# A graph layer and an eight-head expert attention: narrower causal rows, and a last attention with four rows of probabilities and sixteen of head 6's output tiles beside it

## The chip, the cores and the metric

The kernel runs on one core of a Trainium2 chip. The metric is the device time of one execution in microseconds; of the kernel before there are three runs and one profiled execution. On the engines the text uses the profile's names: PE (TensorE) multiplies, ACT (ScalarE), DVE (VectorE) and POOL (GpSimd) work beside it, SP (SyncE) starts plain loads and stores.

## The reference, cut to what matters

```python
def _L0_ffn_ref(x, w_q, w_k, w_gate, value_experts, output_experts):   # B=1, N=1250, D=1024, 8 heads of 64, 8 experts
    q = (x @ w_q)...; k = (x @ w_k)...
    gates = jax.nn.sigmoid(x @ w_gate)
    sel = jnp.argmax(gates, axis=-1)                  # one expert for each token and head
    gm = one_hot(sel, EXPERTS) * gates
    values = jnp.einsum('bhne,ehdk,bnd->bhnk', gm, value_experts, x)
    sim = jnp.einsum('bhid,bhjd->bhij', q * SCALE, k)
    sim = jnp.where(causal_mask, jnp.finfo(sim.dtype).min, sim)   # causal_mask: above the diagonal
    attn = jax.nn.softmax(sim, axis=-1)
    out = jnp.einsum('bhij,bhjk->bhik', attn, values)
    out = jnp.einsum('bhne,ehkd,bhnk->bhnd', gm, output_experts, out)
    return out.sum(axis=1)

x = x + _L0_gnn_ref(_layernorm(x), edge_index, L0_gnn_W, L0_gnn_b)   # 40000 edges, 1250 nodes
x = x + _L0_ffn_ref(_layernorm(x)[None], ...)[0]
```

## The kernel before, in words

Tokens stand in ten tiles of 128 rows (`TILES`, `P`). The first third of the time is the graph layer, which the change leaves alone but for the making of a smaller mask constant at its start. Then come eight heads. Every product with weights is made from a high and a low part in a float32 kind that the profile shows as fp32r: three matmuls (`three`, L690 to L694) for one product, or two where one side has one part only.

**An attention** goes row by row, one row i of 128 queries for each token tile. `sim_row` (L1474) multiplies the row's queries with the keys of the first `w` tokens, in pieces of up to 512 columns, high part (L1490) and low part (L1491), into PSUM banks 2 to 4, and adds the causal mask with a bf16 matmul (L1494). `w` is `(i // 2 + 1) * 2 * P`: 256, 256, 512, 512, up to 1280, so an even row has 128 columns more than causality needs. DVE takes the row's maximum (`row_max`, L2033), ACT the exponential with its sum (`exps`, L1074), DVE scales it (`row_norm`, L2052). The next `sim_row` waits for the exponential of this one, as the banks are the same. Two rows are a pair q, held in `prob[:, i % 2]`. When a pair is complete, `attend_step` (L1241) turns it: step k makes four PE transposes (L1275) into one of two banks, ACT copies the high part (`pT_hi`, L1083), DVE the low part (`pT_lo`, L2058), and two steps later four matmuls of 256 columns (L1267, L1268) multiply them with the values. Pair q has q+1 such blocks and q+3 steps.

**Heads 0 to 6** run their attention inside the value product of the next head (`values_and_attention`, L1587): PE's program has ten value tiles of eight products each, and the attention's steps lie between the products, in an order written out by hand.

**Outputs** of a head go by expert: the rows are scattered to DRAM sorted by expert (`scatter_rows`, L889, ten indirect DMAs from POOL), loaded back by SP (`load_sorted`, L760), turned in groups of four tiles (`s_group`, L1524, through bank 4, `s_hi_part` L1168 and `s_lo_part` L2119), and multiplied with the tile's expert in 17 output tiles (`y_tile`, L1527, `CAP` = 17): four matmuls of 512 columns, two for each half. ACT copies the left half from PSUM (L1175), DVE the right one (L2126), and POOL adds the tile to the result in DRAM with an indirect DMA (`scatter_y`, L914). Seven tile buffers go round (`Y_LAST`), and their count starts again at each head.

**The last attention** (head 7) has no value product to lie in. Head 5's 17 output tiles and head 6's first 8 (`BESIDE`) are put beside it, by the table `units`: three in each of the rows 1 to 5, two in each of the rows 6 to 10. They all use banks 0 and 1 (`y_bank`), so each half of a tile waits on PE for the copy of the same half of the tile before it. In an even row ACT copies the pair's `pT_hi` blocks and the tiles first and comes to the row's exponential last; in an odd row, which has no steps, the exponential is first. One or two chunks of output weights are split after the rows 1, 2 and 4 to 7 (`chunks_at_last`; ACT and DVE, two halves each). After row 9 `turn_rows_part` (L1507) folds head 7's first eight token tiles, through banks 0 and 1; POOL scatters them ahead of head 6's tile 6. After row 10 the last two are folded and scattered, PE makes head 6's tiles 8 to 16, and then head 7's 17.

POOL's order at the end, where `BESIDE` is 8:

```python
for j in range(CAP):
    if j == BESIDE - 2:
        scatter_rows(HEADS - 1, 0)
    if j == BESIDE:
        scatter_rows(HEADS - 1, 1)
    scatter_y(HEADS - 2, j)
take_ids(HEADS - 1)
```

Of the kernel before, what the change touches and what calls it, by code (L numbers as in the profile page):

```python
# [32 lines left out]
P = 128  # L33
# [55 lines left out]
LAST_SLOTS = RING  # L89
# [5 lines left out]
BESIDE = 8  # L95
# [100 lines left out]
def build(nc, x, src, dst, gnn_w, gnn_b, w_q, w_k, w_gate, value_experts, output_experts, out):  # L196
    with ExitStack() as ctx:
# [36 lines left out]
        causal = r.put("causal", [P, 2, 2 * P], BF16)  # L234
# [108 lines left out]
        far_lo = at("far_lo", 4 * HALF * LAST_SLOTS, [P, FAR_SLOTS, HALF], F32R)  # L343
        r = Region(2 * 4 * HALF * LAST_SLOTS)
# [4 lines left out]
        y_far = r.put("y_far", [P, D], F32)  # L349
# [313 lines left out]
        units = {1: [(first, j) for j in range(0, 3)], 2: [(first, j) for j in range(3, 6)],  # L663
                 3: [(first, j) for j in range(6, 9)], 4: [(first, j) for j in range(9, 12)],
                 5: [(first, j) for j in range(12, 15)], 6: [(first, j) for j in range(15, CAP)],
                 **{7 + i: [(second, 2 * i), (second, 2 * i + 1)] for i in range(4)}}
        groups_after = {1: (first, 1), 2: (first, 2), 3: (first, 3), 4: (first, 4), 6: (second, 0), 7: (second, 1)}
        chunks_at_last = {1: ("O", second, 4, 6), 2: ("O", second, 6, 8),
                          **{4 + i: ("O", second + 1, i, i + 1) for i in range(4)}}
# [122 lines left out]
        def _(pool):  # L792
# [10 lines left out]
            pool.memset(causal[:, :, :], 0.0).then_inc(consts, 1)  # L803
# [4 lines left out]
            for i in range(2):  # L808

                pool.affine_select(out=causal[:, i, :], in_=causal[:, i, :], compare_op=ALU.is_ge, fill=NEG,  # L810
                                   base=P * i, pattern=[[-1, 2 * P]], channel_multiplier=1).then_inc(consts, 1)
            pool.wait_ge(consts, 12)
# [129 lines left out]
        def _(act):  # L942
# [124 lines left out]
            def exps(g, i, w):  # L1067
                n = 10 * g + i
                act.wait_ge(neg_done, n + 1)

                wait(act, pT_pe, 15 * g + (i // 2) * (i // 2 + 1) // 2)
                if i == 1 and 2 <= g < HEADS - 1:
                    sums_sent(act, g - 2, (0, 1))
                act.activation(prob[:, i % 2, 0:w], bank[:, 2:5, :].rearrange("p b c -> p (b c)")[:, 0:w], ACT.Exp,  # L1074
                               bias=rowstat[:, 0, i % 2:i % 2 + 1], scale=SCALE,
                               accum_out=rowstat[:, 1, i % 2:i % 2 + 1]).then_inc(exp_done, 1)
# [18 lines left out]
            def attention(g, beside):  # L1095

                for i in range(TILES + 1):
                    ready = due(g, i)
                    if ready:
                        pT_hi_parts(*ready)  # L1100
                    if i < TILES:
                        exps(g, i, (i // 2 + 1) * 2 * P)
                    if ready:
                        o_part(*ready)
                    if i == 0 and g:
                        rows_part(g - 1, 5)
                    if i in beside:
                        split_hi(act, *beside[i])

            def last_attention(g):  # L1110

                for i in range(TILES + 1):
                    ready = due(g, i)
                    mine = units.get(i, [])
                    steps = ready[1] + 1 if ready else 0
                    if not steps and i < TILES:
                        exps(g, i, (i // 2 + 1) * 2 * P)
                    for k in range(max(steps, len(mine))):
                        if k < steps:
                            pT_hi_part(*ready, k)  # L1120
                        if k < len(mine):
                            y_part(*mine[k])
                        if k == steps - 1 and i < TILES:
                            exps(g, i, (i // 2 + 1) * 2 * P)
                    if i in groups_after:
                        s_hi_part(*groups_after[i])
                    if ready:
                        o_part(*ready)
# [48 lines left out]
            def output(h, beside={}, begin=0):  # L1177

                for j in range(begin, CAP):
# [27 lines left out]
            s_hi_part(HEADS - 2, BESIDE // JOBS)  # L1207
            output(HEADS - 2, {BESIDE + i: ("O", HEADS - 1, 4 + i, 5 + i) for i in range(4)}, BESIDE)
# [5 lines left out]
        def _(pe):  # L1214
# [26 lines left out]
            def attend_step(ready, k):  # L1241
# [13 lines left out]
                if 2 <= k <= q + 2:  # L1255
# [9 lines left out]
                    for jj in range(2):  # L1265
                        u = 2 * j + jj
                        pe.matmul(o, vv[:, u, :], pT_hi[:, nj % 2, cols(jj, 2 * P)], start=u == 0, stop=False)  # L1267
                        last = pe.matmul(o, vv[:, u, :], pT_lo[:, nj % 2, cols(jj, 2 * P)], start=False,  # L1268
                                         stop=u == 2 * q + 1)
                    last.then_inc(pv_pe, 1)  # L1270
                if k <= q:
                    wait(pe, pT_lo_done, n - 1)
                    for jj in range(2):
                        for i in range(2):
                            last = pe.transpose(bank[:, 5 + n % 2, (2 * jj + i) * P:(2 * jj + i + 1) * P],  # L1275
                                                prob[:, i, cols(2 * k + jj)], ident[:, :])
# [72 lines left out]
            pe.wait_ge(consts, 12)  # L1349
# [124 lines left out]
            def sim_row(g, i):  # L1474
                n = 10 * g + i
                w = (i // 2 + 1) * 2 * P
# [9 lines left out]
                for c in range(0, w, HALF):  # L1486
# [5 lines left out]
                    if e == w:  # L1492
                        edge = bank[:, 2 + c // HALF, e - c - 2 * P:e - c]
                        last = pe.matmul(edge, ident_b[:, :], causal[:, i % 2, :], start=False, stop=True,  # L1494
# [32 lines left out]
            def y_tile(g, j, place):  # L1527
# [9 lines left out]
                if g == HEADS - 2 and j == BESIDE - 2:  # L1537
# [3 lines left out]
                if g == HEADS - 2 and j == BESIDE + 1:  # L1541
# [14 lines left out]
            def output(g, first, before={}, after={}, begin=0):  # L1556

                now_at = first
                for j in range(begin, CAP):
# [84 lines left out]
            for i in range(1, TILES + 1):  # L1644
                if i == 8:
                    pe.wait_ge(s_lo_done, WORDS * (HEADS - 2) + 2)
# [3 lines left out]
                for k in range(QUADS + 2):  # L1650
                    attend_step(due(HEADS - 1, i), k)
                    if k < len(mine):
                        of, j = mine[k]
                        y_tile(of, j, at_of[of, j // JOBS][j % JOBS])
                if i in groups_after:
                    at_of[groups_after[i]] = places(*groups_after[i])
                    s_group(*groups_after[i])
                if i == TILES - 1:
                    pe.wait_ge(y_act, CAP * (HEADS - 2) + BESIDE - 2)
# [5 lines left out]
            pe.wait_ge(exp_done, 10 * HEADS)  # L1665
            second_at = places(HEADS - 2, BESIDE // JOBS)
            s_group(HEADS - 2, BESIDE // JOBS)
            output(HEADS - 2, second_at, begin=BESIDE)
# [6 lines left out]
        def _(dve):  # L1675
# [131 lines left out]
            dve.wait_ge(consts, 12)  # L1807
# [232 lines left out]
            def row_norm(g, i, w):  # L2040
# [11 lines left out]
                dve.tensor_scalar(prob[:, i % 2, 0:w], prob[:, i % 2, 0:w], rowstat[:, 3, one], None,  # L2052
# [8 lines left out]
            def attention(g, beside):  # L2061

                for i in range(TILES + 1):
                    w = (i // 2 + 1) * 2 * P
# [15 lines left out]
            def last_attention(g):  # L2080

                for i in range(TILES + 1):
                    ready = due(g, i)
                    mine = units.get(i, [])
                    steps = ready[1] + 1 if ready else 0
                    w = (i // 2 + 1) * 2 * P
                    if i < TILES:
                        row_max(g, i, w)
                    for k in range(max(steps + 1, len(mine))):
                        if k < steps:  # L2090
                            pT_lo_part(*ready, k)
# [30 lines left out]
            def y_part(g, j):  # L2122

                dve.wait_ge(y_pe[1], CAP * g + j + 1)
# [3 lines left out]
            def output(h, beside={}, begin=0):  # L2128

                for j in range(begin, CAP):  # L2130
# [43 lines left out]
            s_lo_part(HEADS - 2, BESIDE // JOBS)  # L2174
            output(HEADS - 2, {BESIDE + i: ("O", HEADS - 1, 4 + i, 5 + i) for i in range(4)}, BESIDE)
# [24 lines left out]
```

## Time and profile before

| | |
|---|---|
| Median of three runs | 1457.77 us (1455.02 to 1462.01) |
| Profiled execution, its own time | 1456.64 us |
| Its span, first to last instruction | 1454.8 us |
| Mean granted clock of PE | 0.959 of full |
| PE busy | 1286.7 us (88%) |
| DVE, ACT, POOL busy | 985.3, 627.6, 440.5 us |

Times inside the profile are counted from the span's start. Heads 0 to 6's attentions lie between about 465 and 1283 us, the last attention between 1283 and 1384 us, and the rest is the output of heads 6 and 7. Two rows of a timeline that begin one after the other give the distance of two instructions; the duration beside each is longer, since matmuls overlap.

### The profile page before, as it was taken

How to read it: one execution, taken by the hardware profiler on the slowest of the kernel's cores; microseconds unless marked ns; L12 is line 12 of the kernel's file. 1: busy time of each engine (PE TensorE's matmuls, PEld its weight loads, DVE VectorE, ACT ScalarE, POOL GpSimd, SP SyncE). 2: the span in 40 equal slices, each digit the busy share in tenths (PEclk: the TensorE clock that was granted, in tenths of full speed). 3: DMA queues.
4: the chain of work that ended last, by engine and by line, in shares of the span. 5: the costliest groups of instructions: out<-in, count | busy, mean ns of one | idle time of the engine just before them, and what ended most of it. 6: DMA issues, size and time to landing. Idle time of an engine off the chain costs nothing.

```text
span 1454.8 us, 24112 instructions
## 1 busy us (share of the span) xinstructions
PE 1286.7 (88%) x8180; PEld 1106.5 (76%) x8180; DVE 985.3 (68%) x1929; ACT 627.6 (43%) x1171; POOL 440.5 (30%) x528
## 2 busy tenths in 40 slices
PE   5678897998899999999999999999999999967764
PEld 4446575787699998997998898899799889944643
DVE  7676886877457654776676686587667667766543
ACT  4667786312311222434443444443434444445442
POOL 4355575000000001106303601620630360055466
PEclk9899999999999999999999999999999999989787
DMA  7000200232704002318415722831841572047468
GB/s 241 1 1 8 53 2 22 81 116 81 226 40 121 16 1 48 105 29 153 126 37 103 142 71 46 157 106 30 149 130 37 93 139 84 24 97 163 76 130 138
DMA packets 127279, 124.43 MB, mean 86 GB/s; under 512 B 99479, under 2 KB 99479, under 8 KB 125111
## 3 DMA queue, kind: packets, MB, share of 16 engines
q1 hardware_dynamic: 105015, 76.56, 18.1%
q0 software_dynamic: 22144, 46.32, 18.0%
q8 instruction: 70, 1.15, 0.3%
q14 instruction: 50, 0.41, 0.1%
HBM read 62.43 MB, written 90.69 MB: 105 GB/s over the span
## 4 chain that ended last, share of the span: by engine, by line
PE 60%; DVE 13%; issue 4%; DMA 3%; ACT 2%; POOL 0%; POOLq 0%; DVEq 0%; ACTq 0%; SPq 0%
PE bank L692 12%; PE bank L693 12%; PE bank L694 12%; PE bank L1393 5%; PE bank L1553 4%; PE bank L1554 3%; DVE rowstat L2033 2%; PE bank L1267 2%; PE bank L1490 2%; DMA out_dram<-y_own,tok 2%; PE bank L1491 2%; DVE pT_lo L2058 2%; PE bank L1268 1%; PE bank L1275 1%; DVE picked L2006 1%
## 5 line engine op out<-in xcount | busy, mean ns | idle before, releaser
L692 PE MATMUL bank<-ring_hi,xT_hi 128*128 128x256 f32 (+1 forms) x1440 | 453.2, 315 | 5.1 <-DVE y_own L2126 4.1
L694 PE MATMUL bank<-ring_hi,xT_lo 128*128 128x256 f32 (+1 forms) x1440 | 430.1, 299 | 0.0
L693 PE MATMUL bank<-ring_lo,xT_hi 128*128 128x256 f32 (+1 forms) x1440 | 429.9, 299 | 0.0
L692 PEld LDWEIGHTS bank<-ring_hi,xT_hi 128*128 128x128 f32 x1440 | 279.8, 194 | 16.3 <-issue 9.2
L694 PEld LDWEIGHTS bank<-ring_hi,xT_lo 128*128 128x128 f32 x1440 | 278.8, 194 | 7.3
L693 PEld LDWEIGHTS bank<-ring_lo,xT_hi 128*128 128x128 f32 x1440 | 279.7, 194 | 3.7
L1083 ACT ACTIVATE pT_hi<-bank 128x512 fp32r<-128x512 f32 x120 | 71.7, 598 | 189.7 <-PE bank L1275 189.7
L914 POOL DMA_INDIRECT out_dram<-y_prob,tok x30 | 46.8, 1558 | 318.7 <-ACT y_prob L1175 310.0
L1074 ACT ACTIVATE prob<-bank,rowstat 128x256 f32<-128x256 f32 (+4 forms) x80 | 72.1, 901 | 145.7 <-DVE rowstat L2037 145.3
L914 POOL DMA_INDIRECT out_dram<-y_own,tok x72 | 113.7, 1580 | 56.4 <-DVE y_own L2126 20.4
L2033 DVE TENSOR_REDUCE rowstat<-bank 128x1 f32<-128x256 f32 (+4 forms) x80 | 76.4, 955 | 76.3 <-PE bank L1494 75.5
L2058 DVE TENSOR_TENSOR pT_lo<-bank,pT_hi 128x512 fp32r<-128x512 f32 x120 | 80.5, 686 | 41.6 <-ACT pT_hi L1083 41.2
L1762 DVE TENSOR_SCALAR onehot<-iota,now,key_offset 128x320 bf16<-128x320 f16 x320 | 98.3, 371 | 8.1 <-issue 5.7
L882 POOL COPY o_rows<-ids 128x10 int32<-128x10 int32 (+2 forms) x9 | 2.4, 265 | 306.8 <-ACT o_rows L1155 306.8
L889 POOL DMA_INDIRECT o_dram<-o_rows,row_at x80 | 81.7, 1021 | 24.7 <-issue 21.6
L2126 DVE COPY y_own<-bank 128x512 f32<-128x512 f32 x72 | 49.7, 690 | 57.8 <-PE bank L1554 44.1
L846 POOL TENSOR_SCALAR dyn<-iota,pool_src 128x128 bf16<-128x128 f16 x92 | 59.8, 659 | 89.3 <-PE bank L1334 87.4
L1267 PE MATMUL bank<-pT_hi,vv 128*128 128x256 f32 x240 | 68.2, 305 | 20.2 <-DVE pT_lo L2058 19.7
L1312 PE MATMUL bank<-onehot 128*128 128x320 bf16 x320 | 63.2, 309 | 25.4 <-DVE onehot L1762 12.1
L589 DVE TENSOR_TENSOR ring_lo<-raw,ring_hi 128x512 fp32r<-128x512 f32 x89 | 58.7, 689 | 37.5 <-ACT ring_hi L574 37.5
L692 PE MATMUL bank<-xT_hi,ring_hi 128*128 128x512 f32 (+3 forms) x216 | 78.6, 364 | 4.0 <-DVE ring_lo L589 4.0
L574 ACT ACTIVATE ring_hi<-raw 128x512 fp32r<-128x512 f32 x97 | 57.2, 624 | 56.6 <-DMA raw<-L_ffn_value_experts_dram 54.9
(250 smaller groups left out, 2736.2 us busy)
## 6 DMA issues: line engine op xcount, KB each, us to landing
raw<-L_ffn_value_experts_dram SPq DMA_DIRECT2D x128, 128.0 KB, 2.8
raw<-_ffn_output_experts_dram SPq DMA_DIRECT2D x128, 128.0 KB, 2.8
o_dram<-o_sorted SPq DMA_DIRECT2D x8, 1096.5 KB, 7.2
o_sorted<-o_dram SPq DMA_DIRECT2D x7, 1096.5 KB, 5.6
h<-in_x_dram SPq DMA_DIRECT2D x9, 512.0 KB, 5.6
xres<-in_x_dram SPq DMA_DIRECT2D x9, 512.0 KB, 3.3
out_dram<-xres SPq DMA_DIRECT2D x9, 512.0 KB, 2.6
raw<-in_L_gnn_W_dram SPq DMA_DIRECT2D x16, 256.0 KB, 4.4
```

The lines of the kernel that those rows point to most:

```text
L692: return [pe.matmul(acc_ap, w_hi, m_hi_ap, start=start, stop=False), pe.matmul(acc_ap, w_hi, m_lo_ap, start=False, stop=False), pe.matmul( ...
L693: pe.matmul(acc_ap, w_hi, m_lo_ap, start=False, stop=False),
L694: pe.matmul(acc_ap, w_lo, m_hi_ap, start=False, stop=stop)]
L889: pool.indirect_dma_start(o_dram[h][:, :], bass.IndirectOffsetOnAxis(ap=row_at[:, t, h:h + 1], axis=0), rows_of(h)[:, t, :], None).then_in ...
L914: pool.indirect_dma_start(out[:, :], bass.IndirectOffsetOnAxis(ap=tok[:, h % 2, j:j + 1], axis=0), y_tile_of(h, j)[:, :], None, bounds_che ...
L1074: act.activation(prob[:, i % 2, 0:w], bank[:, 2:5, :].rearrange("p b c -> p (b c)")[:, 0:w], ACT.Exp, bias=rowstat[:, 0, i % 2:i % 2 + 1], ...
L1083: act.activation(pT_hi[:, n % 2, :], bank[:, 5 + n % 2, :], ACT.Copy).then_inc(pT_hi_done, 1)
L1267: pe.matmul(o, vv[:, u, :], pT_hi[:, nj % 2, cols(jj, 2 * P)], start=u == 0, stop=False)
L1393: last = pe.matmul(bank[:, 2 * (t % 2) + n, :], a[:, t % 2, u, :], of[:, u, cols(n, HALF)], start=(begin and u == 0), stop=(end and u == T ...
L1762: return dve.tensor_scalar(to, iota[:, :], of, key_offset[:, b:b + 1], ALU.subtract, ALU.is_equal)
L2033: dve.tensor_reduce(rowstat[:, 2, i % 2:i % 2 + 1], bank[:, 2:5, :].rearrange("p b c -> p (b c)")[:, 0:w], AX_X, ALU.max).then_inc(max_don ...
L2058: dve.tensor_tensor(pT_lo[:, n % 2, :], bank[:, 5 + n % 2, :], pT_hi[:, n % 2, :], ALU.subtract).then_inc(pT_lo_done, 1)
```

## The change

1. **Causal width.** In all eight attentions a row is `(i + 1) * P` columns wide. Mask and mask matmul are 128 columns. Of a pair's last block, whose second key tile is hidden from the pair's first row, three tiles are turned and not four, and its two matmuls with the second key tile are 128 columns wide.
2. **Four rows.** The last attention keeps four rows of probabilities (rows with i % 4 of 2 and 3 in new buffers), so ACT takes every row's exponential first. `DUE` spreads the steps over the rows by hand.
3. **Tiles.** `BESIDE` is 16: head 6's tiles 0 to 15 lie beside the last attention, only tile 16 after it. Rows 1 to 10 have 3, 3, 4, 4, 3, 3, 4, 3, 2 and 4 tiles. POOL scatters head 7's first eight rows ahead of head 6's tile 12, and its last two ahead of tile 16. The last four weight chunks are split after tile 16.
4. **Copies.** Of the tiles beside the attention ACT copies both halves where j % 3 is 1 (11 of 33).
5. Buffers are moved to make room (`y_far`, the last weight slots).

```diff
+BESIDE = CAP - 1
-        causal = r.put("causal", [P, 2, 2 * P], BF16)
+        causal = r.put("causal", [P, P], BF16)
+        def act_copies_both(h, j):
+            return is_beside(h, j) and j % 3 == 1
+        def prob_of(g, i, of):
+            if g == HEADS - 1 and i % 4 >= 2:
+                return prob_last[i % 4 - 2][:, of]
+            return prob[:, i % 2, of]
-        units = {1: [(first, j) for j in range(0, 3)], 2: [(first, j) for j in range(3, 6)],
...
+        counts = {1: (3, 0), 2: (3, 0), 3: (4, 0), 4: (4, 0), 5: (3, 0), 6: (0, 3), 7: (0, 4), 8: (0, 3), 9: (0, 2), 10: (0, 4)}
+        groups_after = {1: (first, 1), 2: (first, 2), 3: (first, 3), 4: (first, 4), 5: (second, 0), 6: (second, 1),
+                        7: (second, 2), 9: (second, 3), 10: (second, 4)}
+        DUE = {2: [(0, 0), (0, 1)], 3: [(0, 2)], 4: [(1, 0), (1, 1)], 5: [(1, 2), (1, 3)], 6: [(2, 0), (2, 1), (2, 2)],
+               7: [(2, 3), (2, 4)], 8: [(3, 0), (3, 1), (3, 2)], 9: [(3, 3), (3, 4), (3, 5)], 10: [(4, k) for k in range(7)]}
...
 # POOL
-                if j == BESIDE - 2:
+                if j == BESIDE - 4:
                     scatter_rows(HEADS - 1, 0)
 # ACT, last_attention
-                    if not steps and i < TILES:
-                        exps(g, i, (i // 2 + 1) * 2 * P)
+                    if i < TILES:
+                        exps(g, i, (i + 1) * P)
 # ACT, y_part
+                if act_copies_both(g, j):
+                    act.wait_ge(y_pe[1], CAP * g + j + 1)
+                    act.activation(y_tile_of(g, j)[:, HALF:D], bank[:, y_bank(g, j) + 1, :], ACT.Copy).then_inc(y_dve, 1)
...
-            s_hi_part(HEADS - 2, BESIDE // JOBS)
-            output(HEADS - 2, {BESIDE + i: ("O", HEADS - 1, 4 + i, 5 + i) for i in range(4)}, BESIDE)
+            y_part(HEADS - 2, BESIDE)
+            split_hi(act, "O", HEADS - 1, 4)
 # PE, attend_step
-                        pe.matmul(o, vv[:, u, :], pT_hi[:, nj % 2, cols(jj, 2 * P)], start=u == 0, stop=False)
+                        half = P * (u == 2 * q + 1)
+                        of = slice(half, 2 * P)
+                        where = slice(jj * 2 * P + half, (jj + 1) * 2 * P)
+                        pe.matmul(o[:, of], vv[:, u, :], pT_hi[:, nj % 2, where], start=u == 0, stop=False,
+                                  skip_group_check=u == 2 * q + 1)
...
-                        for i in range(2):
+                        for i in range(k == q and jj == 1, 2):
 # PE, sim_row
-                w = (i // 2 + 1) * 2 * P
+                w = (i + 1) * P
 # DVE, last_attention
-                        if k == steps and i < TILES:
-                            row_norm(g, i, w)
+                        if k == 1 and i < TILES:
+                            row_norm(g, i, (i + 1) * P)
```

## Rows read from the trace of the kernel before

**Rows 1.** Windows: start:end, length, busy PE, PEld, DVE, ACT, POOL; clock, DMA, GB/s

```profile
570.00:1283.00 713.00, 681.48 (x4840) 625.89 (x4839) 497.12 (x844) 306.45 (x534) 199.60 (x157) 0.99 0.42 92
1283.00:1372.00 89.00, 61.52 (x258) 44.43 (x259) 57.11 (x107) 43.27 (x81) 47.30 (x35) 0.83 0.62 120
1372.00:1415.00 43.00, 27.65 (x113) 19.89 (x112) 19.31 (x30) 19.09 (x34) 28.30 (x24) 0.82 0.63 124
```

**Rows 2.** Waits of PE, 570 to 1283 us: in total, times, longest

```profile
PE bank L1267 <- DVE pT_lo L2058: 14.3, 30, 0.7
```

**Rows 3.** Timeline of PE inside head 6's attention: start, duration, instruction

```profile
1201.06 0.40 PE L1491 MATMUL bank<-kl_st,q_st 128*128 128x512 f32 x1
1201.29 0.28 PE L1490 MATMUL bank<-kh_st,q_st 128*128 128x256 f32 x1
...
1201.53 0.28 PE L1494 MATMUL bank<-causal,ident_b 128*128 128x256 bf16 x1
1201.65 0.60 PE L1275 MATMUL bank<-ident,prob 128*128 128x128 f32 x4
1202.00 0.36 PE L692 MATMUL bank<-ring_hi,xT_hi 128*128 128x256 f32 x1
```

**Rows 4.** Timeline of PE: the fold of head 5's twenty half tiles

```profile
1182.92 2.34 PE L1507 MATMUL bank<-fold,oT 128*128 128x64 f32 x20
```

**Rows 5.** Lines L1267 and L1275, weight loads: ns min, median, max

```profile
L1267 PEld LDWEIGHTS bank<-pT_hi,vv x240: 186/188/330, 478.0 to 1383.3; 128*128 128x128 f32 x120
L1275 PEld LDWEIGHTS bank<-ident,prob x480: 138/141/337, 475.8 to 1381.3; 128*128 128x128 f32 x160
```

**Rows 6.** Timeline of DVE, last attention: row maxima of two widths

```profile
1324.63 0.95 DVE L2033 TENSOR_REDUCE rowstat<-bank 128x1 f32<-128x768 f32 x1
...
1333.42 1.21 DVE L2033 TENSOR_REDUCE rowstat<-bank 128x1 f32<-128x1024 f32 x1
```

**Rows 7.** Timeline of PE, last attention: row 4, row 5, the fold after row 9

```profile
1316.23 0.48 PE L1553 MATMUL bank<-ring_hi,last_s_hi 128*128 x1
1317.83 0.49 PE L1553 MATMUL bank<-ring_hi,last_s_hi 128*128 x1
...
1327.51 0.79 PE L1553 MATMUL bank<-ring_hi,last_s_hi 128*128 x1 [3.96 <-ACT y_ring_lo L1175]
1329.59 0.79 PE L1553 MATMUL bank<-ring_hi,last_s_hi 128*128 x1
...
1368.16 3.52 PE L1507 MATMUL bank<-fold,oT 128*128 128x64 f32 x16 [0.22 <-ACT y_ring_lo L1175]
```

**Rows 8.** Timeline of POOL from the fold to the last tile

```profile
1373.28 1.01 POOL L889 DMA_INDIRECT o_dram<-o_rows,row_at  x1 [0.28 <-POOL o_rows L882]
...
1383.45 1.61 POOL L914 DMA_INDIRECT out_dram<-y_far,tok  x1 [0.30 <-issue]
...
1388.71 0.99 POOL L889 DMA_INDIRECT o_dram<-o_rows,row_at  x1 [0.30 <-issue]
1391.04 1.59 POOL L914 DMA_INDIRECT out_dram<-y_own,tok  x1 [1.34 <-DVE y_own L2126]
...
1415.31 1.57 POOL L914 DMA_INDIRECT out_dram<-y_own,tok  x1 [5.19 <-ACT y_own L1175]
...
1445.01 1.55 POOL L914 DMA_INDIRECT out_dram<-y_own,tok  x1 [0.30 <-issue]
```

**Rows 9.** Timeline of SP, and the DMA issues: head 7's sorted rows

```profile
1391.27 0.33 SPq L760 DMA_DIRECT2D sorted_last<-o_dram  x1
...
sorted_last<-o_dram SPq DMA_DIRECT2D x1, 1096.5 KB, 5.9
```

**Rows 10.** Timeline of PE: the second fold, a group of four turned, its first tile

```profile
1384.36 0.63 PE L1507 MATMUL bank<-fold,oT 128*128 128x64 f32 x4 [0.56 <-ACT oT L1093]
1385.04 0.79 PE L1524 MATMUL bank<-ident,o_sorted 128*128 128x128 f32 x4
1387.38 0.79 PE L1553 MATMUL bank<-far_hi,last_s_hi 128*128 x1 [1.55 <-DVE last_s_lo L2119]
```

More of the change, by code:

```diff
@@ L1112, in last_attention @@
                 for i in range(TILES + 1):
-                    ready = due(g, i)
                     mine = units.get(i, [])
-                    steps = ready[1] + 1 if ready else 0
-                    if not steps and i < TILES:
[L1117 to L1120, printed above, removed]
+                    steps = DUE.get(i, [])
+                    if i < TILES:
+                        exps(g, i, (i + 1) * P)
+                    for k in range(max(len(steps), len(mine))):
+                        if k < len(steps):
+                            q, j = steps[k]
+                            if j <= q:
+                                pT_hi_part(g, q, j)
+                            if j == q + 2:
+                                o_part(g, q)
                         if k < len(mine):
                             y_part(*mine[k])
-                        if k == steps - 1 and i < TILES:
-                            exps(g, i, (i // 2 + 1) * 2 * P)
                     if i in groups_after:
                         s_hi_part(*groups_after[i])
-                    if ready:
-                        o_part(*ready)
                     if i == TILES - 1:
@@ L1175, in y_part, with output @@
                 act.activation(y_tile_of(g, j)[:, 0:HALF], bank[:, y_bank(g, j), :], ACT.Copy).then_inc(y_act, 1)
-            def output(h, beside={}, begin=0):
-                for j in range(begin, CAP):
+                if act_copies_both(g, j):
+                    act.wait_ge(y_pe[1], CAP * g + j + 1)
+                    act.activation(y_tile_of(g, j)[:, HALF:D], bank[:, y_bank(g, j) + 1, :], ACT.Copy).then_inc(y_dve, 1)
+            def output(h, beside={}):
+                for j in range(CAP):
                     y_part(h, j)
@@ L1266, in attend_step @@
                         u = 2 * j + jj
-                        pe.matmul(o, vv[:, u, :], pT_hi[:, nj % 2, cols(jj, 2 * P)], start=u == 0, stop=False)
-                        last = pe.matmul(o, vv[:, u, :], pT_lo[:, nj % 2, cols(jj, 2 * P)], start=False,
-                                         stop=u == 2 * q + 1)
+                        half = P * (u == 2 * q + 1)
[3 more added lines that the diff above has]
+                                  skip_group_check=u == 2 * q + 1)
+                        last = pe.matmul(o[:, of], vv[:, u, :], pT_lo[:, nj % 2, where], start=False, stop=u >= 2 * q,
+                                         skip_group_check=u == 2 * q + 1)
                     last.then_inc(pv_pe, 1)
@@ L1492, in sim_row @@
                     if e == w:
-                        edge = bank[:, 2 + c // HALF, e - c - 2 * P:e - c]
-                        last = pe.matmul(edge, ident_b[:, :], causal[:, i % 2, :], start=False, stop=True,
+                        edge = bank[:, 2 + c // HALF, e - c - P:e - c]
+                        last = pe.matmul(edge, ident_b[:, :], causal[:, :], start=False, stop=True,
                                          skip_group_check=True)
@@ L1554, in y_tile, with output @@
                     pe.matmul(bank[:, b + i, :], low[:, G % 2, j % JOBS, :], of, start=False, stop=True).then_inc(y_pe[i], 1)
-            def output(g, first, before={}, after={}, begin=0):
+            def output(g, first, before={}, after={}):
                 now_at = first
-                for j in range(begin, CAP):
+                for j in range(CAP):
                     if j in before:
@@ L1649, in _ @@
                 mine = units.get(i, [])
-                for k in range(QUADS + 2):
-                    attend_step(due(HEADS - 1, i), k)
+                steps = DUE.get(i, [])
+                for k in range(max(len(steps), len(mine))):
+                    if k < len(steps):
+                        attend_step((HEADS - 1, steps[k][0]), steps[k][1])
                     if k < len(mine):
@@ L1664, in _ @@
             turn_rows_part(HEADS - 1, 1, 8, TILES)
[L1665 to L1668, printed above, removed]
+            y_tile(HEADS - 2, BESIDE, at_of[HEADS - 2, BESIDE // JOBS][BESIDE % JOBS])
             third_at = places(HEADS - 1, 0)
@@ L2082, in last_attention @@
                 for i in range(TILES + 1):
-                    ready = due(g, i)
                     mine = units.get(i, [])
-                    steps = ready[1] + 1 if ready else 0
-                    w = (i // 2 + 1) * 2 * P
+                    steps = DUE.get(i, [])
                     if i < TILES:
[L2088 to L2091, printed above, removed]
+                        row_max(g, i, (i + 1) * P)
+                    for k in range(max(len(steps), len(mine), 2)):
+                        if k < len(steps) and steps[k][1] <= steps[k][0]:
+                            pT_lo_part(g, *steps[k])
                         if k < len(mine):
                             y_part(*mine[k])
-                        if k == steps and i < TILES:
-                            row_norm(g, i, w)
+                        if k == 1 and i < TILES:
+                            row_norm(g, i, (i + 1) * P)
                     if i in groups_after:
@@ L2126, in y_part, with output @@
                 dve.tensor_copy(y_tile_of(g, j)[:, HALF:D], bank[:, y_bank(g, j) + 1, :]).then_inc(y_dve, 1)
-            def output(h, beside={}, begin=0):
-                for j in range(begin, CAP):
+            def output(h, beside={}):
+                for j in range(CAP):
                     y_part(h, j)
@@ L2173, in _ @@
             last_attention(HEADS - 1)
-            s_lo_part(HEADS - 2, BESIDE // JOBS)
-            output(HEADS - 2, {BESIDE + i: ("O", HEADS - 1, 4 + i, 5 + i) for i in range(4)}, BESIDE)
+            y_part(HEADS - 2, BESIDE)
+            split_lo(dve, "O", HEADS - 1, 4)
             s_lo_part(HEADS - 1, 0)
```

61 lines of the change are left out of this document (34 added, 27 removed).

## The prediction

> **What bounds the kernel now.** I read the windows by stage first, then PE's waits, then the timelines. In heads 1 to 6 PE is busy for 681.5 of 713 us at a granted clock of 0.99, DVE for 497 [rows 1]; PE's only large wait there is for `pT_lo`, 14.3 us in 30 pieces [rows 2]. So from 570 to 1283 us a nanosecond taken from PE is a nanosecond of the kernel, nearly. Behind 1283 us that ends: PE is busy for 61.5 of 89 us at 0.83 of the clock, then 27.7 of the next 43 [rows 1]. There the time is set by chains. In the last attention a row goes PE, DVE maximum, ACT exponential, and ACT comes to a tile's copy only then, so PE sits: 3.96 us in row 5 before the second tile [rows 7]. From 1415.31 us on POOL sets the pace: head 7's 17 tiles begin there over 29.7 us (to 1445.01), 1.856 for each of sixteen distances, and the span ends 9.8 us after the last begins [rows 8]. Before that stands POOL's idle piece of 5.19 us, in which head 7's first tile waits for a buffer that head 6's last tiles still hold [rows 8]. So two questions: what PE gains in heads 0 to 6, and when POOL can begin head 7.
>
> **Part 1, heads 0 to 6: what the narrow rows take from PE.** Distances come from [rows 3], at full clock: a 512-column fp32r matmul 1201.06 to 1201.29, 0.23 us; 256 columns 0.12; the mask 0.12; four transposes 0.35, so 0.088 each. For each head:
> - Scores. Rows 2 and 6 have pieces of 384 columns for 512, two matmuls each: halfway between 0.23 and 0.12 is 0.175, so 4 x 0.055 = 0.22 us. Rows 0, 4 and 8 have 6 matmuls of 128 columns for 256: see below.
> - Mask. Ten matmuls of 128 columns for 256. At the slope of the fp32r pieces (0.11 us for 256 columns) one is worth 0.055, so 0.55; no less than 0.32, were it not to fall below a transpose's 0.088. I take 0.5.
> - Transposes. Five less, 5 x 0.088 = 0.44.
> - Values. Ten matmuls of 128 columns for 256: see below.
> - The wait for `pT_lo`. It hangs on DVE, behind the row maximum, and it falls in even rows. There the maximum is 128 columns shorter: (1.21 - 0.95)/2 = 0.13 us [rows 6]. With 30 waits in some seven heads, four a head, that is up to 0.5; the PE work dropped between the maximum and the wait lengthens the wait again, so I take 0.3, between 0 and 0.5.
>
> The 16 fp32r matmuls of 128 columns are the unknown: the trace has none under 256. From below: a transpose, as many columns of as many bytes, 0.088, a gain of 0.03 each. From above: the only matmuls of f32 under 256 columns that are no transposes, the fold, 20 x 64 columns in 2.17 us without the tail of the last (2.34 less 0.17), 0.109 for 64 [rows 4], so 0.218 for 128: a loss of 0.10 each. Nearest is the 256-column matmul itself, the same kind and the same weights: its weight load is 188 ns where a transpose's is 141 [rows 5], and 0.088 x 188/141 = 0.117, so the load would hold the distance where it is. I take no change, 0.
>
> The fold's row shows 64 columns in 109 ns, 1.7 ns a column, where an fp32r matmul has 0.46 [rows 3, 4]. The Trainium skill ("FP8 and Floating Point Precision", on the precisions of the array) says that true FP32 takes four passes through the array; by that rule the trace agrees, as 4 x 64 columns at 2.4 GHz are 107 ns. The Trainium skill's "TensorE: Matmul & The Clock Gate" (Terms) has the transpose mode four times faster for FP32; by that the transpose is no fair price for a multiply, and the sum would lose its lower end.
>
> Sum: 0.22 + 0.5 + 0.44 + 0.3 = 1.46 us a head, seven heads, **10.2 us gained**. With 0.088 for a narrow one, 16 x 0.03 x 7 = 3.4 more, 13.6. With 0.218, 16 x 0.10 x 7 = 11.2 less, a loss of 1.0. The narrower exponential and scaling lie beside PE and are worth nothing here; were PE not the bound, DVE's 497 of 713 us would leave the same order.
>
> **Part 2, the last attention to the fold.** The fold ends at 1371.68 us [rows 7]. Up to it the new table has 29 tiles for 23. A tile more costs what lies between two tiles in a row: 1.60 us at full clock (1316.23 to 1317.83), 2.08 at half (1327.51 to 1329.59) [rows 7]. I take 1.6, since fuller rows should hold the clock: 6 x 1.6 = 9.6 us, at most 12.5. Even rows lose an overlap: ACT now stands at the exponential before it frees bank 0, as it does in odd rows. The odd-row piece is 3.96 us [rows 7], 1.4 of it in row 5 DVE's work on a chunk that rows 2, 4 and 8 meet differently; for rows 2, 4, 6 and 8 I take 1.8 each, 7 us (0 to 16). Against it the steps: half of them move into odd rows, where PE sits anyway. In rows 3, 5, 7 and 9 stand eight steps, of which those ahead of the sitting cost nothing: some 5 us less (3 to 8). A shorter maximum in four even rows, 0.13 each [rows 6], and as an estimate as much again for the exponential, 1 us less. ACT's second copies are 0.6 us for DVE's 0.69 and change little; behind them on ACT is the next `pT_hi`, and cover for 11 x 0.6 us is ACT's idle half (43 busy of 89 us [rows 1]); without that cover it would be 6.6 us. Sum: 9.6 + 7 - 5 - 1 = **10.6 us later**, the fold at about 1382.3, before part 1 is taken off.
>
> **Part 3, from the fold to head 7's first tile on POOL.** Before: 1371.68 to 1415.31, 43.6 us. After, POOL is the chain: from the fold's end to the first row scatter 1.6, eight of them to 1383.45, 10.2; then four tiles of head 6 stand ahead of the last two row scatters where two stood, 4 x 1.86 = 7.4; those two with their ids, 2.5 (from 1383.45 + 2 x 1.86 to 1389.70) [rows 8]; to SP's load 1.6, its landing 5.9 [rows 9]; four turned and split, 2.3 [rows 10]; tile, copy and start on POOL 3.7 (1387.38 to 1391.04, head 6's tile 8) [rows 8, 10]. Sum 35.2. That is **8.4 us earlier** relative to the fold. Row 10, with two tiles more, hides behind POOL: in the kernel before the second fold comes 12.7 us after the first ended [rows 7, 10], with two tiles more some 16, and POOL comes to the last rows at 19.2. The weight splits of about 5 us that follow tile 16 hide in the 5.9 us load. The tail from POOL's first to the end stays 39.5 us.
>
> **Sum.** -10.2 + 10.6 - 8.4 = -8.0 us. From the profiled execution's 1456.64 (1.84 above its span, which I leave as it is) that is 1448.6; the median of the runs stands 1.1 above it, so 1449.8. Rounding and the smaller mask at the start (POOL has three instructions where it had four) pull a little down: **1449 us**.
>
> **Rivals.**
> - **Narrow matmuls cost as the fold does** (0.218). For it: the only row of f32 under 256 columns. Against: the fold's operands are f32, these fp32r. Part 1 is then +1.0, and the sum +3.2: 1461 us. This is the other side; it decides from a price of 0.19 on (8.0 us over 112 matmuls is 0.071 above 0.118).
> - **The last attention slips further**: the even rows sit as long as the odd ones (16 us instead of 7) while the clock stays at 0.83. Then part 2 is some 19, and the sum near +0.4: 1458.
> - **The fuller last attention holds PE at full clock.** The windows show 0.83 there and single rows at 1.00 [rows 1, 7]; at full clock a tile's four matmuls take 4 x 0.23 = 0.92 us [rows 3], at half twice that. If half of the 23 tiles gain 0.7, part 2 falls by 8: 1441.
> - That nothing moves as tiles only change places cannot be: part 1 stands apart from it.
>
> **How the numbers follow.** Forecast 0.40, the fold's price 0.22, the slip 0.18, the clock 0.20. About 0.5% (7.3 us) is what a measurement can tell from no change, so faster means under 1450.5. Of the forecast's share 0.27 falls there, of the clock's 0.20, of the slip's 0.02: 0.49. Of slower (over 1465) the fold's price gives 0.09, the slip 0.04: 0.13. The rest, 0.38, is within. The range goes from the clock's case with a cheap narrow matmul, 1438, to the fold's price with some of the slip, 1465.
>
> **What would show it.** In heads 1 to 6 the narrow L1490, L1267 and L1268 rows: distance 0.12, 0.09 or 0.22; the stretch from head to head (some 120 us) shorter by 1.5. PE's waits for `pT_lo` under 14. The fold's end against 1371.68 less part 1; POOL with no gap between the row scatters and tiles 12 to 15; POOL idle for about 15 us before head 7; PE's clock in the last attention. Wrong I am if POOL is not the chain after the fold, or if narrow matmuls cost over 0.19.

## The result and the profile after

The changed kernel took 1451.94 us (median of 7 runs, 1448.68 to 1454.17), the kernel before beside it 1459.31 us (7 runs); the ratio is 0.9958, with a 95% interval of 0.9944 to 0.9972. That is 6.1 us faster by the ratio (4.1 to 8.2); the two medians themselves lie 7.4 us apart. Forecast were 1449 us and -8.0 us, with 0.49 for faster by over 0.5% and 0.38 for within it; the measured 0.42% is within it. The profiled execution took 1451.94 us with a span of 1450.2 us, 4.6 us under the span before.

Four marks cut both spans: the ids of head 6's rows on POOL (the last attention has begun), the ids of head 7's first eight rows (the fold behind row 9 is done), head 7's first output tile on POOL, and the last tile. The timeline of POOL in the changed kernel (start, duration, instruction):

```profile
1275.43 0.20 POOL L898 COPY o_rows<-ids 128x10 int32<-128x10 int32 x1 [75.11 <-ACT o_rows L1171]
...
1376.57 0.20 POOL L898 COPY o_rows<-ids 128x8 int32<-128x8 int32 x1 [1.36 <-ACT o_rows L1171]
...
1393.10 1.84 POOL L930 DMA_INDIRECT out_dram<-y_own,tok  x1 [0.30 <-issue]
1394.38 0.76 POOL L898 COPY o_rows<-ids 128x2 int32<-128x2 int32 x1
1395.42 1.14 POOL L905 DMA_INDIRECT o_dram<-o_rows,row_at  x1 [0.28 <-POOL o_rows L898]
1396.87 0.99 POOL L905 DMA_INDIRECT o_dram<-o_rows,row_at  x1 [0.30 <-issue]
...
1404.34 0.21 POOL L916 COPY tok<-sorted_last 128x17 int32<-128x17 int32 x1 [4.58 <-DMA sorted_last<-o_dram]
1410.73 1.57 POOL L930 DMA_INDIRECT out_dram<-y_own,tok  x1 [6.19 <-DVE y_own L2150]
...
1440.95 1.54 POOL L930 DMA_INDIRECT out_dram<-y_own,tok  x1 [0.31 <-issue]
```

The same marks in the timeline of POOL before, of which [rows 8] have the last two:

```profile
1283.74 0.20 POOL L882 COPY o_rows<-ids 128x10 int32<-128x10 int32 x1 [76.34 <-ACT o_rows L1155]
...
1372.80 0.20 POOL L882 COPY o_rows<-ids 128x8 int32<-128x8 int32 x1 [1.76 <-ACT o_rows L1155]
```

| Stretch, us | before | after | difference | forecast |
|---|---|---|---|---|
| Start to the last attention | 1283.74 | 1275.43 | -8.31 | -10.2 |
| Last attention, to the ids behind the fold | 89.06 | 101.14 | +12.08 | +10.6 |
| From there to head 7's first tile | 42.51 | 34.16 | -8.35 | -8.4 |
| Head 7's tiles and the end | 39.49 | 39.47 | 0.0 | 0 |

The windows of the changed kernel, the first two and the third to be set beside [rows 1] (window, length, busy PE, PEld, DVE, ACT, POOL, clock, DMA share, GB/s):

```profile
562.00:1275.00 713.00, 678.34 (x4848) 624.75 (x4846) 496.18 (x850) 308.01 (x539) 198.60 (x157) 0.99 0.42 92
1275.00:1376.00 101.00, 70.63 (x287) 50.32 (x287) 54.16 (x104) 52.05 (x99) 56.92 (x41) 0.78 0.67 126
1376.00:1411.00 35.00, 16.31 (x75) 12.59 (x76) 13.59 (x21) 14.51 (x27) 19.15 (x19) 0.67 0.40 95
```

PE in the last attention is now busy for 70.6 of 101 us, 70% where it was 69%, and its clock is 0.78 where it was 0.83: more work beside it, but the row is longer too, so it is no fuller. Nor is the lower clock the longer table's: narrow_alone below, with the old table, has 0.77 between the same two marks. Behind the fold the clock is 0.67.

PE's timeline inside head 6's attention shows the narrow matmuls, to be set beside [rows 3]:

```profile
1193.54 0.40 PE L1513 MATMUL bank<-kh_st,q_st 128*128 128x512 f32 x1
1193.78 0.40 PE L1514 MATMUL bank<-kl_st,q_st 128*128 128x512 f32 x1
1194.01 0.22 PE L1513 MATMUL bank<-kh_st,q_st 128*128 128x128 f32 x1
1194.07 0.27 PE L1514 MATMUL bank<-kl_st,q_st 128*128 128x128 f32 x1
1194.19 0.23 PE L1517 MATMUL bank<-causal,ident_b 128*128 128x128 bf16 x1
1194.25 0.61 PE L1298 MATMUL bank<-ident,prob 128*128 128x128 f32 x4
```

A narrow fp32r matmul has a distance of 0.06 us as the first of a pair and 0.12 as the second, the mask 0.06: the three take 0.24 us where three wide ones took 0.36 [rows 3]. So a narrow fp32r one costs 0.09 on the average, the cheap end of the range (a transpose's 0.088), and nothing like the fold's 0.218.

This mask stands ahead of transposes, as three of a head's ten do. The other seven stand ahead of a value product, and there the narrow mask gains nothing. The timeline of PE at one such row, first before, then changed:

```profile
1194.96 0.28 PE L1494 MATMUL bank<-causal,ident_b 128*128 128x256 bf16 x1
1195.00 0.37 PE L692 MATMUL bank<-ring_hi,xT_hi 128*128 128x256 f32 x1
1195.20 0.28 PE L693 MATMUL bank<-ring_lo,xT_hi 128*128 128x256 f32 x1
```

```profile
1187.68 0.23 PE L1517 MATMUL bank<-causal,ident_b 128*128 128x128 bf16 x1
1187.71 0.36 PE L710 MATMUL bank<-ring_hi,xT_hi 128*128 128x256 f32 x1
1187.92 0.28 PE L711 MATMUL bank<-ring_lo,xT_hi 128*128 128x256 f32 x1
```

From the mask to the second matmul of the product it is 0.24 us either way.

PE's waits for `pT_lo` did not shrink; they are fewer and longer (the waits of PE in the changed kernel between 560 and 1283 us, beside [rows 2]):

```profile
PE bank L1289 <- DVE pT_lo L2082: 14.6, 24, 0.8
```

### The profile page after: what moved, and what is told of

Same layout as the page of the kernel before. It is cut to its first block, busy times and chain, and to the rows that moved or that the text cites. A ratio compares the mean times of both kernels' runs of the same rounds, so it can differ in the third digit from the quotient of the medians.

```text
span 1450.2 us, 24012 instructions
## 1 busy us (share of the span) xinstructions
PE 1274.4 (88%) x8139; PEld 1096.8 (76%) x8140; DVE 969.9 (67%) x1918; ACT 628.9 (43%) x1182; POOL 439.7 (30%) x527
## 4 chain that ended last, share of the span: by engine, by line
PE 58%; DVE 13%; issue 5%; ACT 3%; DMA 2%; POOL 1%; POOLq 0%; DVEq 0%; ACTq 0%; SPq 0%
PE bank L710 12%; PE bank L711 11%; PE bank L712 11%; PE bank L1416 5%; PE bank L1576 4%; PE bank L1577 4%; DVE rowstat L2057 2%; PE bank L1289 2%; DVE picked L2030 2%; PE bank L1513 2%; PE bank L1514 2%; PE bank L1291 1%; DVE pT_lo L2082 1%; PE bank L1298 1%; PE bank L1530 1%
## 5 line engine op out<-in xcount | busy, mean ns | idle before, releaser
L1091 ACT ACTIVATE prob<-bank,rowstat 128x128 f32<-128x128 f32 (+4 forms) x80 | 67.8, 847 | 149.5 <-DVE rowstat L2061 148.9
L2057 DVE TENSOR_REDUCE rowstat<-bank 128x1 f32<-128x128 f32 (+4 forms) x80 | 71.0, 888 | 70.5 <-PE bank L1517 70.2
L2150 DVE COPY y_own<-bank 128x512 f32<-128x512 f32 x67 | 46.2, 689 | 53.5 <-PE bank L1577 47.3
L1289 PE MATMUL bank<-pT_hi,vv 128*128 128x256 f32 x240 | 64.7, 291 | 18.6 <-DVE pT_lo L2082 18.0
## 6 DMA issues: line engine op xcount, KB each, us to landing
o_dram<-o_sorted SPq DMA_DIRECT2D x8, 1096.5 KB, 7.1
o_sorted<-o_dram SPq DMA_DIRECT2D x7, 1096.5 KB, 5.5
```

The lines of the kernel that those rows point to most:

```text
L1091: act.activation(prob_of(g, i, slice(0, w)), bank[:, 2:5, :].rearrange("p b c -> p (b c)")[:, 0:w], ACT.Exp, bias=rowstat[:, 0, i % 2:i % ...
L1289: pe.matmul(o[:, of], vv[:, u, :], pT_hi[:, nj % 2, where], start=u == 0, stop=False, skip_group_check=u == 2 * q + 1)
L2057: dve.tensor_reduce(rowstat[:, 2, i % 2:i % 2 + 1], bank[:, 2:5, :].rearrange("p b c -> p (b c)")[:, 0:w], AX_X, ALU.max).then_inc(max_don ...
```

## The experiments

All kernels below were timed in five rounds beside the kernel before, whose medians lay between 1456.28 and 1457.28 us. Two theories stood against each other at first. Mine: part 1 (narrow rows) is the gain, and the new last attention with its sixteen tiles is a loss of a few microseconds. The rival: the new end is a gain as well, or all of it.

**narrow_alone.** The kernel before with part 1 of the change and nothing else:

```diff
-                w = (i // 2 + 1) * 2 * P
+                w = (i + 1) * P
...
-                        for i in range(2):
+                        for i in range(k == q and jj == 1, 2):
```

> Part 1 alone in the kernel before: narrow rows in all eight attentions, the last attention's tables and tail as they were. Theory (heads 0 to 6 gain some 7 us because PE bounds them; parts 2 and 3 cancel up to +4): this kernel is 7 to 8 us faster than the one before, 1451 to 1452, so as fast as the changed kernel or a little faster, and its fold row of head 6 stands 7 us ahead of the one before. Rival (the gain is the new last attention's): at most 2 us faster than before.

Measured: 1445.15 us, ratio 0.9924 (0.9907 to 0.9940), 11 us faster than before, more than was expected, and faster than the changed kernel. Its fold of head 6 stands at 1265.80 us for 1277.87, 12.1 ahead where 7 were expected. Its last attention lasts 88.65 us between the marks, the next stretch 42.77: both as in the kernel before. The rival falls: part 1 alone is more than the whole change.

**wide_new_end.** The reverse: the changed kernel with the old widths (mask and buffers with them).

```diff
-                w = (i + 1) * P
+                w = (i // 2 + 1) * 2 * P
-        prob_last = [r.put("prob_2", [P, 7 * P], F32), r.put("prob_3", [P, 8 * P], F32)]
+        prob_last = [r.put("prob_2", [P, 8 * P], F32), r.put("prob_3", [P, 8 * P], F32)]
```

> The changed kernel with the old widths everywhere: parts 2 to 4 of the change without part 1. Theory: the last attention gives 12 us away and the chain behind it takes 8 back, so this kernel is 2 to 5 us slower than the one before. Rival (the new last attention is a gain of its own): 2 to 5 us faster than the one before.

Measured: 1462.09 us, ratio 1.0036 (1.0023 to 1.0049), 5 us slower than before. Between the marks 104.48 and 34.00 us: 15.4 given away, 8.5 taken back. So parts 2 to 4 together cost 5 us, and from this side part 1 is worth 11 to 12.

**turns_values and scores_mask** divide part 1: the first has three transposes and narrow value matmuls, the second narrow scores, mask, maximum, exponential and scaling. In scores_mask the hidden key tile of a pair's last block is still turned and multiplied, and holds old numbers instead of zeros; its output is not the layer's, and only its time is used.

```diff
 # turns_values, in attend_step
+                        half = P * (u == 2 * q + 1)
...
 # scores_mask, in sim_row, row_max, exps, row_norm
+                w = (i + 1) * P
```

> The kernel before with only the attention steps made narrow: three transposes for four in a pair's last block and 128 columns for 256 in its last two value matmuls; scores and mask keep their old widths. Theory (part 1 is PE work at the price of its rows: five transposes of 0.088 us and ten narrow matmuls saving 0.03 each, less what PE's waits for pT_lo take back): 0.4 to 0.7 us a head, 3 to 5 us faster than the kernel before, the rest of part 1 being the scores and the mask. Rival (the waits for pT_lo give it all back, since the chain through DVE is as long as it was): within 1 us of before.

> The kernel before with only scores, mask, row maximum, exponential and scaling made narrow; transposes and value matmuls as before. Theory (additive prices in heads that PE bounds, 121.37 us from fold to fold before, 120.11 with all of part 1, 120.94 with turns and values alone): a distance of 120.5 to 120.6 in an undisturbed head, and 5 to 6 us faster than before. Rival (the parts overlap, one hides the other): a distance under 120.3 or over 120.9.

What tells them apart from noise is the distance of two folds, which is one head of the steady part. The timeline of PE in three kernels, first turns_values, then scores_mask, then narrow_alone:

```profile
1056.10 2.34 PE L1511 MATMUL bank<-fold,oT 128*128 128x64 f32 x20
1177.06 2.34 PE L1511 MATMUL bank<-fold,oT 128*128 128x64 f32 x20
```

```profile
1053.32 2.34 PE L1505 MATMUL bank<-fold,oT 128*128 128x64 f32 x20
1173.91 2.34 PE L1505 MATMUL bank<-fold,oT 128*128 128x64 f32 x20
```

```profile
1052.05 2.34 PE L1509 MATMUL bank<-fold,oT 128*128 128x64 f32 x20
1172.12 2.34 PE L1509 MATMUL bank<-fold,oT 128*128 128x64 f32 x20
```

The same line in the kernel before, two folds of an undisturbed head:

```profile
815.87 2.34 PE L1507 MATMUL bank<-fold,oT 128*128 128x64 f32 x20
937.24 2.34 PE L1507 MATMUL bank<-fold,oT 128*128 128x64 f32 x20
```

That is 121.37 us a head before, 120.96 with turns and values narrow (-0.41), 120.59 with scores and mask (-0.78), 120.07 with all (-1.30): nearly the sum, 1.19. Of the totals turns_values has 1450.56 us, ratio 0.9956 (0.9942 to 0.9971), and scores_mask 1446.02 us, 0.9930 (0.9908 to 0.9952), 6 and 10 us. The heads explain 3 and 5 of these, and 9 of narrow_alone's 11. In the profiles the rest is clock, which differs from one profile to the next. Before, the head behind the first fold takes 124.31 us (570.17 to 694.48) and two later ones 122.84 at 0.99 of the clock; narrow_alone has 121.0 there and one later head of 121.58. Of the 12.1 us by which its last attention begins earlier, some 9 are so the narrow rows and some 3 the clock; turns_values and scores_mask gain some 4 that way. Whether the medians of the timed runs hold the same share was not tried.

PE's waits for `pT_lo` in such a head show what the narrow parts do to them: 2.4 us before, 2.6 in turns_values, where only work between the maximum and the wait is dropped, 2.2 in scores_mask, where the maximum is shorter, and 2.5 in the changed kernel.

**four_rows_25.** To divide the last attention's loss: narrow_alone with part 2's order (four rows, every exponential first, the steps spread by `DUE`), but 25 tiles beside it and 9 behind. The buffers are moved as in the change (part 5).

```diff
-                    if not steps and i < TILES:
-                        exps(g, i, (i + 1) * P)
+                    if i < TILES:
+                        exps(g, i, (i + 1) * P)
```

> The kernel narrow_alone with part 2's order only: four rows of probabilities, every exponential first on ACT, the steps spread as the change spreads them, but still 25 tiles beside the attention and 9 behind it. Theory (putting the exponential first in even rows costs more than the spread steps give back): from the ids of head 6 to those of head 7's first rows 90 to 92 us where narrow_alone has 88.7, so 1 to 3 us slower than narrow_alone; the other 10 us of the changed kernel's slip are its six more tiles. Rival (the order is a gain, and the tiles alone cost the 12 us): 2 us or more faster than narrow_alone.

Measured: 1447.49 us, ratio 0.9932 (0.9917 to 0.9947), and 91.83 us between the marks: 3.2 more than narrow_alone. That is one profile of the new order; the old order with narrow rows and the same 25 tiles has 88.65, 89.43 and 88.45 in three (narrow_alone and narrow_copies). The order is so probably a small loss of its own, but it is not shown: the totals have overlapping intervals, and rows_at_14 below lasts 103.81 us between the marks although it is the changed kernel up to the fold. The changed kernel's 101.14 and 100.52 us (below) leave 9 us for its six more tiles up to the fold, 1.5 each; the 103.81 would leave 12, 2.0 each.

**changed_again.** The changed kernel beside these on one chip.

> The changed kernel as it is, beside the others on one chip, for the same stretches in a second profile. Every theory expects 6 to 9 us less than the kernel before, and some 5 us more than narrow_alone.

Measured: 1448.25 us, ratio 0.9952 (0.9934 to 0.9970), 7 us faster than before; between the marks 100.52 and 34.26 us. So the stretches of the result hold in a second profile, while its span, 1440.1 us, is 10 us shorter than the first one's: 8.7 of that lie ahead of the last attention (1266.75 for 1275.43).

**shared_copies and narrow_copies** test part 4 from both sides: the changed kernel with DVE copying every right half, and narrow_alone with ACT copying both halves where j % 3 is 1.

```diff
 # shared_copies
-            return is_beside(h, j) and j % 3 == 1
+            return False
```

> The changed kernel with DVE copying the right half of every tile, as before. Theory (ACT's second copy of 0.60 us takes the place of 0.69 us on DVE, and both lie in the same loop): within 1.5 us of the changed kernel. Rival (ACT's second copies relieve a DVE that bounds the rows): 4 us slower, 11 tiles by some 0.4 us.

> The kernel narrow_alone with part 4 only: ACT copies both halves of every third tile beside the last attention (9 of 25). Theory (0.60 us on ACT takes the place of 0.69 us on DVE): within 1.5 us of narrow_alone. Rival (they relieve DVE): 2 us or more faster.

Measured: shared_copies 1450.13 us, 0.9955 (0.9940 to 0.9970), the changed kernel's own ratio; narrow_copies 1443.99 us, 0.9913 (0.9898 to 0.9928), and run once more 1444.84 us, 0.9924 (0.9905 to 0.9942), narrow_alone's own. Between the marks shared_copies has 104.36 us, above both profiles of the changed kernel, but rows_at_14 below, which has ACT's copies, 103.81. What these 3 us are, which come and go between profiles with the same copies, is open. Part 4 is worth nothing that these runs can show.

**rows_at_14.** If POOL's queue is the chain behind the fold, then two of head 6's tiles, forecast at 1.86 us each, stand ahead of two scatters whose rows are ready: ACT had copied them by 1387.77, and POOL came to their ids at 1394.38. One line moves them up:

```diff
-                if j == BESIDE:
+                if j == BESIDE - 2:
                     scatter_rows(HEADS - 1, 1)
```

> The changed kernel, with head 7's last two row scatters on POOL ahead of head 6's tile 14 instead of tile 16. Nothing else moves. Theory (from the fold on POOL's queue is the chain: two tiles of 1.86 us stand ahead of two scatters that are ready): 3.7 us faster than the changed kernel, with SP's load of the sorted rows 3.7 us earlier after the first row scatter. Rival (PE, the weight splits or the tile buffers set head 7's first tile): within 1 us of the changed kernel.

Measured: 1450.42 us, 0.9955 (0.9941 to 0.9969): no gain. The queue did move, the ids come 13.6 us behind the first mark for 17.8, but the stretch to head 7's first tile is 33.54 us for 34.16. The DMA issues between 1384 and 1405 us in rows_at_14 (KB, us to landing) show where it went:

```profile
sorted_last<-o_dram SPq DMA_DIRECT2D x1, 1096.5 KB, 7.1
out_dram<-y_own,tok POOLq DMA_INDIRECT x4, 6.2
o_dram<-o_rows,row_at POOLq DMA_INDIRECT x2, 3.8
```

and the same in the changed kernel between 1388 and 1411 us:

```profile
sorted_last<-o_dram SPq DMA_DIRECT2D x1, 1096.5 KB, 5.0
out_dram<-y_own,tok POOLq DMA_INDIRECT x4, 6.3
o_dram<-o_rows,row_at POOLq DMA_INDIRECT x2, 3.0
```

Moved up, the scatters and the load run beside three output tiles, and land in 3.8 and 7.1 us for 3.0 and 5.0. SP's load also starts 6.4 us behind the ids for 4.9. Of the 4.2 us that POOL is earlier 3.6 are lost so. My chain was right as far as the queue; that its DMAs would keep their times was not.

**twelve.** Between 8 tiles beside and 16 there might be a best. narrow_copies with 12, and head 7's first eight rows scattered four tiles ahead of the end of these instead of two:

```diff
-BESIDE = 8
+BESIDE = 12
...
+                 7: [(second, j) for j in range(0, 3)], 8: [(second, j) for j in range(3, 6)],
+                 9: [(second, j) for j in range(6, 8)], 10: [(second, j) for j in range(8, 12)]}
```

> The kernel narrow_copies with 12 of head 6's tiles beside the last attention in place of 8: three in the rows 7 and 8, two in row 9, four in row 10, the old order of exponentials. Theory (a tile beside costs about 1.5 us before the fold and takes 1.86 off POOL behind it, as long as POOL's last tile of head 6 and its landing, and not the load of the sorted rows, let head 7 begin): the fold 3 us later than in narrow_copies, head 7's first tile 4.5 to 5 us nearer to it, in sum 1 to 3 us faster than narrow_copies. Rival (tiles beside cost what they save): within 1 us.

Measured: 1443.17 us, 0.9905 (0.9890 to 0.9921), beside 1444.84 us of narrow_copies: within the noise. Against this second profile of narrow_copies the fold comes 2.0 us later (90.47 for 88.45), against its first 1.0 (89.43). The stretch behind it shrinks by 1.5 us (41.02 for 42.53) or 1.9 (42.87), where 4.5 to 5 were expected. In the DMA issues between 1381 and 1398 us the load, with five output tiles started from 3.3 us ahead of it to 4.7 behind, takes 10.1 us, where narrow_copies has 6.0 and the changed kernel 5.0:

```profile
sorted_last<-o_dram SPq DMA_DIRECT2D x1, 1096.5 KB, 10.1
out_dram<-y_own,tok POOLq DMA_INDIRECT x3, 9.7
o_dram<-o_rows,row_at POOLq DMA_INDIRECT x2, 4.3
```

It is the fastest kernel of the study with narrow_copies and narrow_alone, which are not told apart. All three beat the kernel before; that they beat the changed one is clearest on one chip, narrow_copies at 0.9898 to 0.9928 against changed_again at 0.9934 to 0.9970.

## Why the prediction was right, and where it was not

The sign and the mechanism hold, a gain in heads 0 to 6 against a small loss at the end, and the time is within 3 us. The terms inside part 1 do not hold; that their sum does is luck. By the terms:

- **Part 1, 10.2 us forecast.** Measured 8.3 between the two profiles, with some clock on both sides, 9.1 by the undisturbed heads (1.30 a head against 1.46), and 11 to 12 by leaving it in or out. Right in size, from three mis-sized terms that cancel. The step "I take no change, 0" for the 16 narrow matmuls was wrong: in each of eight pairs the first gains 0.06 and the second nothing, 0.03 on the average, the bound from below, 0.48 us a head. The weight load of 188 ns, from which I took the price, does not hold the distance. The mask's 0.5 was too much: 0.06 in three rows of ten and nothing in seven, 0.18; I had read its price off the one kind of row where the width counts. And the 0.3 for shorter waits for `pT_lo` was wrong: 14.6 us after, 14.3 before. What scores_mask takes off them (0.2 a head) turns_values puts back. With these the sum is 0.22 + 0.18 + 0.44 + 0.48 = 1.32, beside 1.30 measured.
- **Part 2, +10.6 forecast, +12.1 and +11.5 measured.** The tiles' 9.6 us stand against 9 (1.5 each, four_rows_25 against the changed kernel), or 12 by the longest profile. The terms for the order, +7 - 5 - 1 = +1, stand against +3.2 in one profile (91.83 against 88.65). Which of the three is off was not tried, and the profiles of one kernel differ by as much.
- **Part 3, -8.4 forecast, -8.35 measured.** The chain stands row for row: ids of the last two rows 17.8 us behind the first ids, the load 4.9 us later, landing in 5.0 where I had 5.9, turned groups and first tile 6.4. POOL's idle time before head 7's first tile was 4.6 us until the load and 6.2 until the tile, 11 in all where about 15 were foreseen. The second fold, at 1386.71 us, came 11.3 us behind the first one's end, where some 16 were foreseen, and hid behind POOL.
- **The rivals.** The fold's price is excluded by the rows. The slip of the last attention by 19 us did not come (12.1), but wide_new_end's 15 is on the way to it. That PE would keep its clock in a fuller attention is wrong: 0.78, not above 0.83.
- The rule of the Trainium skill in "TensorE: Matmul & The Clock Gate" (Terms), that the transpose mode is four times faster for FP32, would have taken away the lower end of the price. The rows do not bear that out for this kind: an fp32r matmul of 128 columns, 0.09 on the average, costs what a transpose does, 0.088 [rows 3]. The four passes that the Trainium skill gives true FP32 in "FP8 and Floating Point Precision" (TensorE Precision Notes) fit the f32 fold alone, 0.109 us for 64 columns [rows 4].

So the balance of the new end: up to the fold six more tiles and the order cost 12 us in the changed kernel's own profiles, up to 15 in others; behind it eight fewer tiles give back 8.4, 1.04 us each and not POOL's 1.86, since from some number on the load of the sorted rows and no longer the tiles decides when head 7 begins. The difference, 4 to 7 us, holds the 4 to 5 us that wide_new_end and narrow_alone show.

## What to carry to other kernels

Where an engine is the bound for 95% of a stretch, cut its instructions there, even by columns: 0.06 to 0.12 us here and there made 1.3 us a head. But take the price of a width from what follows the instruction: the narrow mask gained 0.06 us ahead of transposes and nothing ahead of a product. Moving work from one chain to another is worth the difference of two prices per piece (here at least 1.5 us paid, 1.04 given back), and the price given back falls once another chain takes over. When an issue on a queue is moved earlier, ask what the DMA will then run beside: the gain can go into the landing.

## What the hardware showed that was not expected

- fp32r matmuls of 128 columns start 0.06 and 0.12 us apart in turns, although each loads its own weights (a load has a duration of 188 ns).
- A bf16 matmul of 128 columns for 256 moved the second matmul behind it by nothing (0.24 us in both) where two fp32r matmuls of 256 columns followed.
- A load of 1096.5 KB landed in 5.0 us nearly alone. With three output tiles started from 3.5 us ahead of it to its landing it took 6.0 (narrow_copies) and 7.1 (rows_at_14), with five 10.1 (twelve): their number is not all that counts.
- The changed kernel differs by 10 us in span between its two profiles: 4.5 us ahead of the first fold (569.56 for 565.08), and 4.1 in the head behind it, where PE's clock differs. The changed kernel's windows from 560 to 600 us in its two profiles, first the one of the result, then changed_again:

```profile
560.00:600.00 40.00, 36.75 (x258) 35.33 (x258) 23.36 (x46) 16.19 (x29) 10.38 (x12) 0.87 0.29 85
```

```profile
560.00:600.00 40.00, 36.76 (x299) 35.28 (x298) 30.11 (x59) 17.77 (x34) 10.78 (x12) 1.00 0.34 101
```

With 0.87 of the clock PE made 258 instructions in those 40 us, with 1.00 it made 299. In the first the head from the fold at 569.56 to the one at 693.85 takes 124.29 us, in the second the same head 120.15 (565.08 to 685.23). What tips the clock to its lower level in one execution and not in the other was not tried. Such a step of 4 us in one head is as large as half of this change; the distance of folds in a head at full clock is steadier than any total.
